# Taking the first layer's values out of PSUM on VectorE with their bias, and making the mask in the fourth slot

### What is the reference?

```python
xl = (x @ W1).reshape(B, N, 4, 128)                        # values of the first layer, four heads
e = leaky_relu(xl·att_src1 [source] + xl·att_dst1 [target], 0.2)
e = where((adj > 0) | eye, e, -1e9)
h = elu(softmax(e, over sources)ᵀ @ xl + b1)               # 512 features
h = the same with one head of 256 features (W2, b2)
x = layernorm(x + h)
e = leaky_relu(x@W·a1 + x@W·a2, 0.2) with the mask adj > 0 # third layer, one head
x = layernorm(x + leaky_relu(softmax(e)ᵀ @ (x@W), 0.2))
```

### Which lines change?

The product of ones with the bias row is dropped. `bias1` now holds the bias (plus 1, as before) in all 128 partitions, and VectorE adds it as it takes a block out of its bank; ScalarE copies no first values any more. VectorE takes blocks 0 and 1 in slot 0, block 2 in slot 1, block 3 in slot 2. The mask of graph n+1 moves from slot 0 to slot 3, and `norm_1` from the end of slot 2 to slot 3, both ahead of `keep_edges` there. GpSimd's `set_diag` moves from slot 2 to slot 4, and the mask's transpose and the next load of adj move behind the spreading of scores in the queue of transfers. At the start the folding of W2 is cut in two with blocks of values taken out between.

```diff
 values_1 (TensorE)
-                    nc.tensor.matmul(to, ones_r[:], bias1[:, g], start=True, stop=False)
...
-                            ins = nc.tensor.matmul(to, left[:, k, nodes], right[:, k, g], start=False,
+                            ins = nc.tensor.matmul(to, left[:, k, nodes], right[:, k, g], start=(k == 0 and i == 0),
...
 values_1_out
-                act.wait_ge(val1_done, n * NB + b + 1)
-                nc.scalar.copy(val1[n % 2][:, b], banks[:].rearrange("p (g n) -> p g n", g=G)[:, :, 0:HX])\
-                    .then_inc(val1_ready, 1)
+                dve.wait_ge(val1_done, n * NB + b + 1)
+                nc.vector.tensor_tensor(val1[n % 2][:, b], banks[:].rearrange("p (g n) -> p g n", g=G)[:, :, 0:HX], bias1[:],
+                                        ALU.add).then_inc(val1_ready, 1)
...
 GpSimd
-                if pos == 2 and 0 <= n + 1 < B:
+                if pos == 4 and n + 1 < B:
+                    if n >= 1:
+                        pool.wait_ge(b_t_ready, units[g + 1].r + 1)
                     set_diag(n + 1)
...
 VectorE, start
-            shift_bias_1()
             fold_1()
             x_low(0)
+            shift_bias_1()
             make_mask(0)
-            fold_2()
+            values_1_out(0, 0)
+            fold_2((0, 1))
+            values_1_out(0, 1)
+            fold_2((2, 3))
+            values_1_out(0, 2)
             fold_3()
+            values_1_out(0, 3)
...
 VectorE, slots
+                if pos in (0, 2) and n + 1 < B:
+                    values_1_out(n + 1, 3 if pos else 0)
                 if after:
                     tops(after)
                     shifted_targets(after)
...
                 if pos == 0 and n + 1 < B:
+                    values_1_out(n + 1, 1)
+                if pos == 3 and 0 <= n - 2 < B:
+                    norm_1(n - 2)
+                if pos == 3 and n + 1 < B:
                     make_mask(n + 1)
...
                 if this and this.row:
                     keep_edges(this)
+                if pos == 1 and n + 1 < B:
+                    values_1_out(n + 1, 2)
...
-                if pos == 2 and 0 <= n - 2 < B:
-                    norm_1(n - 2)
```

More of the change, by code:

```diff
@@ L122, in gat_kernel @@
         w1_lo = sb("w1_lo", [P, KD, G, HX], F32R)
-        bias1 = sb("bias1", [P, G, HX], F32R)
+        bias1 = sb("bias1", [P, G, HX])
         w2_hi = sb("w2_hi", [P, KH, DX], F32R)
@@ L184, in gat_kernel @@
         att2s, att2d, att3 = rows[:, 0:DO], rows[:, DO:2 * DO], rows[:, 2 * DO:4 * DO]
-        b1_in = x1[0]
         const0 = sem("const0")
@@ L391, in turn_mask @@
                                  transpose=True).then_inc(mt_loaded, 16)
-            b1_row = b1.rearrange("(o n) -> o n", o=1)
-            sp.dma_start(b1_in[0:1, :], b1_row).then_inc(b1_loaded, 16)
-            sp.dma_start(b1_in[32:33, :], b1_row).then_inc(b1_loaded, 16)
             sp.dma_start(row1s, as1.rearrange("(o h) f -> o (h f)", o=1)).then_inc(rows_in, 16)
@@ L404, in _ @@
                     load_x(0)
+            for g in range(G):
+                for c in range(2):
+                    h = 2 * g + c
+                    sp.dma_start(bias1[:, g, c * FX:c * FX + F],
+                                 b1.rearrange("(o n) -> o n", o=1)[:, h * F:(h + 1) * F].to_broadcast([P, F]))\
+                        .then_inc(b1_loaded, 16)
             load_adj(0)
@@ L414, in _ @@
             for n in range(-1, B):
[L415 to L418, removed]
                 if 4 <= n + 2 < B:
@@ L428, in _ @@
                     spread_scores(n + 1)
+                if n + 1 < B:
+                    turn_mask(n + 1)
+                if 1 <= n + 2 < B:
+                    load_adj(n + 2)
                 if n >= 3:
@@ L441, in _ @@
             nc.gpsimd.memset(ones_r[:].bitcast(F32), 1.0).then_inc(consts, 1)
-            nc.gpsimd.memset(bias1[:].bitcast(F32), 0.0).then_inc(const0, 1)
+            nc.gpsimd.memset(bias1[:, :, HC:HX], 0.0).then_inc(const0, 1)
             nc.gpsimd.memset(w1[:, :, :, 0:HC].rearrange("p k g (c n) -> p k g c n", n=FX)[:, :, :, :, F:FX], 0.0)\
@@ L449, in _ @@
             pool.wait_ge(const0, 2)
-            nc.gpsimd.memset(bias1[0:1, :, 0:HC].rearrange("p g (c n) -> p g c n", n=FX)[:, :, :, F:FX].bitcast(F32), 1.0)\
+            nc.gpsimd.memset(bias1[:, :, 0:HC].rearrange("p g (c n) -> p g c n", n=FX)[:, :, :, F:FX], 1.0)\
                 .then_inc(consts, 1)
@@ L711, in weight_sums @@
             def weight_sums():
-                pe.wait_ge(folded, 2 * KD * H + G + 2 * KH)
+                pe.wait_ge(folded, 2 * KD * H + 2 * KH)
                 g_wait(0)
@@ L752, in _ @@
             pe.wait_ge(w1_lo_ready, 1)
-            pe.wait_ge(bias1_ready, 2 * G)
             for b in range(NB):
@@ L894, in values_2_out @@
                     nc.scalar.copy(val2[:, b, 0:DX], g_bank(b % 2)[:, 0:DX]).then_inc(val2_ready, 1)
-            def values_1_out(n, b):
-                act.wait_ge(val1_done, n * NB + b + 1)
-                banks = bUU[b - 1] if n == 0 and b in (1, 2) else bG
-                nc.scalar.copy(val1[n % 2][:, b], banks[:].rearrange("p (g n) -> p g n", g=G)[:, :, 0:HX])\
-                    .then_inc(val1_ready, 1)
             def third_out(u, g):
@@ L914, in first_heads @@
                     leaky(this, range(NB))
-                if g == 2:
-                    values_1_out(1, 0)
                 if 1 <= g <= 4:
                     exps(this)
-                if 2 <= g <= 3:
-                    values_1_out(1, g - 1)
                 if older:
@@ L924, in first_heads @@
                     high_part(oldest)
-                if g == 4:
-                    values_1_out(1, 3)
                 if older:
@@ L930, in first_heads @@
                     x_out(2)
-                    act.wait_ge(folded, 2 * KD * H + G + 2 * KH)
+                    act.wait_ge(folded, 2 * KD * H + 2 * KH)
                     nc.scalar.copy(w2_hi[:], w2).then_inc(w2_hi_ready, 1)
@@ L939, in _ @@
             x_out(0)
-            for b in range(NB):
-                values_1_out(0, b)
             for g in range(LAST + 1):
@@ L957, in _ @@
                     normalize(older)
-                if pos == 0 and batch:
-                    values_1_out(n + 1, 0)
                 if pos == 4 and third:
@@ L965, in _ @@
                     row_into_bank(units[g + 2])
-                if pos == 2 and batch:
-                    values_1_out(n + 1, 3)
                 if pos == 3 and second:
@@ L973, in _ @@
                     exps(this)
-                if pos in (0, 1) and batch:
-                    values_1_out(n + 1, pos + 1)
                 if third_layer:
@@ L1236, in shift_bias_1, with values_1_out, fold_2 @@
                 dve.wait_ge(consts, 10)
-                dve.wait_ge(b1_loaded, 32)
+                dve.wait_ge(b1_loaded, 16 * H)
                 for g in range(G):
[L1239 to L1248, removed]
+                    features = bias1[:, g, 0:HC].rearrange("p (c n) -> p c n", n=FX)[:, :, 0:F]
+                    nc.vector.tensor_scalar(features, features, 1.0, None, ALU.add).then_inc(bias1_ready, 1)
+            def values_1_out(n, b):
+                dve.wait_ge(val1_done, n * NB + b + 1)
+                if (n, b) == (0, 0):
+                    dve.wait_ge(bias1_ready, G)
+                banks = bUU[b - 1] if n == 0 and b in (1, 2) else bG
+                nc.vector.tensor_tensor(val1[n % 2][:, b], banks[:].rearrange("p (g n) -> p g n", g=G)[:, :, 0:HX], bias1[:],
+                                        ALU.add).then_inc(val1_ready, 1)
+            def fold_2(ks):
                 dve.wait_ge(w23_in, 96)
-                for k in range(KH):
+                for k in ks:
                     fold(w2[:, k, 2:DX], att2s, w2[:, k, 0:1])
@@ L1288, in first_heads @@
                     elu(older)
+                if 1 <= g <= 4:
+                    values_1_out(1, g - 1)
                 if g == 3:
```

### What did one profiled run look like?

The page is one execution under the profiler, slowest core; times in us unless marked ns, Lnnn a source line. Parts: engine busy times, 40 slices in busy tenths (PEclk is TensorE's granted clock), DMA queues, the critical chain, the costliest instruction groups (busy, mean ns, idle before and its releaser), DMA issues.

```text
span 878.2 us, 16939 instructions
## 1 busy us (share of the span) xinstructions
PE 830.6 (95%) x5884; PEld 777.3 (89%) x5884; DVE 748.5 (85%) x1964; ACT 692.5 (79%) x1302; POOL 276.9 (32%) x245
## 2 busy tenths in 40 slices
PE   6798989999999999999999999999999999998896
PEld 4688888898999989899998989999998999888775
DVE  6868796979799797979979797997979799896766
ACT  2677868879697988979697887969788796978563
POOL 0002010135333513433351343335234343533422
PEclk9899999999999999999999999999999999999999
DMA  9223032321403242140323224031422401210002
GB/s 246 60 73 113 9 109 61 97 74 43 148 28 109 61 121 73 48 147 25 109 61 121 73 50 145 25 109 66 120 69 58 136 25 38 61 37 14 24 1 72
DMA packets 76524, 67.21 MB, mean 77 GB/s; under 512 B 38804, under 2 KB 57364, under 8 KB 76440
## 3 DMA queue, kind: packets, MB, share of 16 engines
q1 hardware_dynamic: 76440, 66.13, 25.9%
HBM read 49.16 MB, written 8.56 MB: 66 GB/s over the span
## 4 chain that ended last, share of the span: by engine, by line
PE 53%; DVE 22%; ACT 18%; issue 6%; POOL 0%; DMA 0%; SPq 0%; POOLq 0%; ACTq 0%; DVEq 0%
PE bUU L595 10%; PE bUU L617 9%; PE bUU L606 9%; PE bG L689 8%; PE bG L707 6%; DVE junk L1049 6%; ACT att L826 5%; DVE att L1049 3%; ACT x L853 3%; PE bG L677 2%; ACT att L841 2%; DVE att L1111 2%; DVE x_lo L1121 2%; DVE att L1107 2%; ACT x_hi L877 2%
## 5 line engine op out<-in xcount | busy, mean ns | idle before, releaser
L595 PE MATMUL bUU<-val,att 128*128 128x129 f32 x2048 | 249.9, 275 | 2.6 <-DVE att L1111 2.6
L595 PEld LDWEIGHTS bUU<-val,att 128*128 128x128 f32 x2048 | 240.6, 192 | 4.6 <-issue 3.6
L1111 DVE SCALAR_TENSOR_TENSOR att<-mask_n,att 128x2048 f32<-128x2048 bf16 x64 | 148.0, 2313 | 79.2 <-ACT att L841 78.5
L826 ACT ACTIVATE att<-bB,val 128x512 f32<-128x512 f32 x208 | 133.0, 730 | 5.2 <-PE bB L555 5.2
L460 POOL TENSOR_SCALAR var_eps<-moments 128x4 f32<-128x4 f32 x29 | 33.1, 1140 | 322.6 <-DVE moments L1160 322.6
L841 ACT ACTIVATE att<-att 128x2048 f32<-128x2048 f32 x64 | 123.6, 1931 | 0.6
L1049 DVE CUSTOM_DVE_ANT_0 junk<-mask_t,a_rows,val 128x512 bf16<-128x512 bf16 x168 | 121.9, 782 | 0.0
L606 PE MATMUL bUU<-val,att 128*128 128x257 f32 x480 | 113.3, 386 | 8.6 <-DVE att L1107 8.6
L606 PEld LDWEIGHTS bUU<-val,att 128*128 128x128 f32 x480 | 87.7, 190 | 26.8 <-DVE att L1107 11.6
L617 PE MATMUL bUU<-val3s,att 128*128 128x256 f32 x480 | 108.3, 379 | 0.2 <-DVE res L1148 0.2
L1049 DVE CUSTOM_DVE_ANT_0 junk<-mask_t,bA,val 128x512 bf16<-128x512 bf16 x152 | 104.2, 744 | 4.6 <-PE bA L555 4.6
(11 more groups left out here) (134 smaller groups left out, 1737.0 us busy)
## 6 DMA issues: line engine op xcount, KB each, us to landing
adj_in<-in_adj_dram SPq DMA_DIRECT2D x16, 1024.0 KB, 5.8
a_rows<-a_rows_dram SPq DMA_DIRECT2D x56, 256.0 KB, 4.4
x_in<-in_x_dram SPq DMA_DIRECT2D x16, 512.0 KB, 6.5
out_dram<-act SPq DMA_DIRECT2D x14, 512.0 KB, 2.8
a_rows<-b_rows_dram SPq DMA_DIRECT2D x14, 256.0 KB, 3.2
b_rows<-b_rows_dram SPq DMA_DIRECT2D x14, 256.0 KB, 3.2
mask_t<-mask_n SPq DMA_TRANSPOSE x64, 2.5
a_rows_dram<-scores_t SPq DMA_DIRECT2D x56, 2.0 KB
```

The source lines that it names most:

```text
L595: ins = nc.tensor.matmul(to[:, (d % 2) * FX:(d % 2 + 1) * FX], p[:, s, d * P:(d + 1) * P], val1[u.batch % 2][:, s, u.index // 2, values], ...
L826: nc.scalar.activation(p[:, b], b_rows[u.index - 2] if u.targets_by_dma else bB[:], ACT.Prelu, bias=a_col(u, b), alpha=SLOPE)\
L1111: nc.vector.scalar_tensor_tensor(flat(p), mask_n[u.batch % 3][:, 0:NB * N], BIG, flat(p), ALU.add, ALU.min)\
```

### How fast was the old version?

| what | value |
|---|---|
| time, median of 3 | 878.89 us |
| profiled execution: time, span | 880.02 us, 878.2 us |
| busy over the span: PE, DVE, ACT, POOL | 830.6 (95%), 748.5 (85%), 692.5 (79%), 276.9 (32%) us |
| busy in one round, 351 to 402 us: PE, DVE, ACT, POOL | 50.38, 45.33, 42.96, 18.86 of 51.00 us |
| chain that ended last, by engine | PE 53%, DVE 22%, ACT 18%, issue 6% |
| granted TensorE clock, 30 to 60 us; 351 to 402 us | 0.89; 1.00 |

### What was expected?

VectorE's list, closed through ScalarE's exp, was taken to bound steady rounds near 51 us, its added and removed 2.6 us cancelling; the ends give 3 us: 878.9 - 3 = 876 us, range 866 to 885.

### What happened to the run time?

The kernel needs nearly the same time, 0.24% less.

The kernel after the change takes 877.03 us (median of 12 runs, 876.03 to 880.55) beside 879.45 us before (12 runs): ratio 0.9976, 95% interval 0.9966 to 0.9985. That is about 2.4 us faster, and 1.0 us above the 876 us forecast.

The account below looks back on a forecast made before the run.

Parts of the forecast that it names:

- That VectorE and ScalarE, not TensorE, set the steady round: Steady rounds: VectorE's list, closed through ScalarE's exp, already takes the whole 51 us; TensorE follows with 0.6 us to spare.
- the eight products: Bias products leaving TensorE each round: about 0.13 us each, 1.0 us a round, 16 us if TensorE alone set the pace.
- TensorE waiting more: Steady rounds after the change: round stays near 51 us, limited by VectorE and ScalarE, so TensorE, losing products, waits more.
- That the additions and the moves cancel: VectorE's list each round: four additions add 2.6 us; mask (1.20) and norm (1.38) moved into its wait remove 2.6 us.
- a steady round stays near 51 us: Steady rounds: with VectorE's added and removed 2.6 us cancelling, the round keeps its length of about 51 us.
- That the ends give 3 us: First 100 us, start and last rounds together: taken as 3 us off 878.9 us.
- the tail: Last rounds: no first values to take out, but the moved norm stays moved; about 1 us won.
- block 3 behind the third fold: Start of the kernel: block 3 stands behind the third fold, about 1 us lost.
- the 2 to 3 us credited to TensorE in the first 100 us: First 100 us, clock at times below full: TensorE paces more there, so 2 to 3 us saved.
- late value additions and TensorE standing at bG: Slots 0 to 2: late additions hold TensorE at bG before second-layer values; 884 us, chance of over 0.2% slower 0.28.
- That masking comes 0.3 us later each round: Slot 3: masking delayed by 0.3 us each round after late value additions, giving 884 us.
- the rival's price: Strongest way to a slower kernel: masking in slot 3 0.3 us later each round, 884 us; chance of over 0.2% slower 0.28.

### Why the prediction held, and what it had wrong

The forecast was 876 us, with VectorE's added and removed work cancelling and 3 us coming from the ends. The measured 877.0 us lies within the range. That it is so near is luck: two steps missed, the steady rounds by 7.0 us and the ends by 6.8 us, in opposite directions.

**That VectorE and ScalarE, not TensorE, set the steady round: right.** The main cause of the small outcome is this. VectorE's list, closed through ScalarE's exp, set the round of 50.92 us before; the change moved two pieces out of it into a wait and put four additions in, so the steady rounds won only 7.0 us, of which the start took back 5.0. With the bias products alone left out of the kernel before, TensorE was busy 49.90 instead of 50.38 of 51 us, and the round stayed at 50.91 us (877.9 us in all). With only the moves (the mask and the norm into VectorE's wait, and with them GpSimd's operation on the mask's diagonal, the mask's transposes and the loads of adj), the kernel took 867.7 us, and TensorE, busy all the time, set a round of 50.19 us. With both, and ScalarE still copying (the bias left out), it took 858.0 us. Taking the values out on VectorE, with the changed start that belongs to it, therefore costs 19 us against what the moves and the dropped products give, 21 us.

Two parts of this step were off. The forecast priced the eight products at 1.0 us a round, 16 us in all; where TensorE did set the round they were worth 0.70 us a round and 9.7 us in all. And it had TensorE waiting more after the change; the shorter round used that up, and TensorE was busy 50.51 of 51.00 us (50.38 before).

**That the additions and the moves cancel: right for the instructions, wrong for the round.** Four additions cost 2.44 us a round by the starts of their neighbours; the norm and the mask had cost 2.40 us. But "a steady round stays near 51 us" failed: it became 50.28 us. The step that failed was to price VectorE's run by busy times as they stood. Some of those had a wait in them. `low`, a 0.17 us operation on four elements a partition behind the tops, took 0.62 us in slot 2 because it stood until GpSimd's addition of the bias to x ended; with the addition of block 3 placed ahead of it, it starts when GpSimd is done. With the moves alone, without the additions, it still took 0.62 us. In the kernel before with GpSimd's addition moved elsewhere, `low` fell to 0.17 us as well, and the masking that then ran beside another GpSimd operation grew from 2.29 to 3.27 us: the kernel took 885.5 us. Of the 0.9 us by which VectorE's run became shorter, 0.45 is this one operation. The rest lies in small pieces in slots 5, 0 and 1; one of them, `elu` in slot 1, is as short (0.69 instead of 0.82 us) with the moves alone, and what shortened the others is not shown. The Trainium skill, in "SBUF — State Buffer", section "Who interferes with whom", says that a VectorE instruction with two inputs in SBUF contends with a GpSimd instruction that reads SBUF, and that of two that contend for the shared ports the one that issues first holds them for its whole length while the other blocks. The traces agree: `low` and the masking have both inputs in SBUF and stood for 0.45 and 0.98 us; the tops out of bA have one of theirs in PSUM, and kept their 0.74 us under the same GpSimd addition, as the value addition out of bG kept its 0.70 us beside another GpSimd operation of 1.04 us.

**That the ends give 3 us: wrong, with the sign.** They cost 3.8 us net: 5.0 lost by the fifth subtraction of x, 1.1 won in the tail. The forecast had three terms. For the tail it had about 1 us won, and 1.1 was. For the start it saw block 3 behind the third fold, 1 us lost; 1.2 was, and the kernel took 1.2 us less when the fold was moved away. The step that failed is the 2 to 3 us credited to TensorE in the first 100 us: with the products alone left out 1.5 us were won there, and in the change a new wait in round 1 took more than that. VectorE takes block 2 out behind a masking of 2.29 us; TensorE, early there, stood 2.24 us at the bank, and all behind it was late by as much. With block 2 taken out ahead of that masking in round 1 alone, the kernel took 874.75 us, 2.3 us less. The forecast had named late value additions and TensorE standing at bG as the way to a slower kernel, but in the steady rounds, where TensorE comes later and they did no harm. Round 1 had grown by 3.5 us, although one masking there, 4.18 us beside GpSimd before, took 2.25 us after; the other 1.3 us were not isolated, nor were the 0.7 us lost between the second and the third subtraction of x.

**That masking comes 0.3 us later each round**, the rival's price, did not happen: the steady round became shorter, 50.28 instead of 50.92 us, and the masking came with it.

### What carries over to other kernels?

An engine at 99% busy may still be the follower: ask which list, closed through its longest wait, has no slack, and price a change by what it takes from that list. The moves into that list's own wait were worth 11.6 us here, while the same eight products a round taken from the 99% busy engine were worth 1.4 us before that move and 9.7 us after it, so the order in which two changes are tried decides what each seems worth. Look at the first rounds by themselves: taking block 2 out behind the masking did no harm in the steady rounds, where TensorE comes late, and stalled it for 2.24 us in round 1, where it comes early.

### What was not expected of the hardware?

- A VectorE instruction's length in the trace can be mostly standing: 4 elements a partition took 0.62 us beside a GpSimd addition of 2.4 us, and 0.17 us without it. A masking of 128x2048 took 2.29 us alone and 3.27 us when GpSimd's 1.15 us operation had started 0.02 us ahead of it.
- The same collision comes back by chance in the kernel after. Six of eleven steady rounds last 50.1 to 50.2 us, but the one from 607.58 to 658.44 us takes 50.86 us. There GpSimd's operation on the diagonal waited 8.01 us for the mask's transposes, began at 653.88 us, and the masking that began at 653.95 us took 3.24 us. Timeline of VectorE and of GpSimd:

```profile
653.95 3.24 DVE L1093 SCALAR_TENSOR_TENSOR att<-mask_n,att 128x2048 f32<-128x2048 bf16 x1
```
```profile
653.88 1.16 POOL L502 TENSOR_TENSOR mask_n<-mask_n,ident_big 128x512 bf16<-128x512 bf16 x1 [8.01 <-DMA mask_t<-mask_n]
```
